# Softmax sums turned onto 128 partitions before they are inverted, with moved units and items, in a gated cross-attention and feed-forward block

**Profile.** The page is one execution under the profiler, slowest core; times in us unless marked ns, Lnnn a source line. Parts: engine busy times, 40 slices in busy tenths (PEclk is TensorE's granted clock), DMA queues, the critical chain, the costliest instruction groups (busy, mean ns, idle before and its releaser), DMA issues.

```text
span 457.0 us, 5330 instructions
## 1 busy us (share of the span) xinstructions
PE 427.1 (93%) x2008; PEld 332.5 (73%) x2008; DVE 290.3 (64%) x393; ACT 284.3 (62%) x279; POOL 174.4 (38%) x118
## 2 busy tenths in 40 slices
PE   4999888989999999999897999899799899999997
PEld 4999777666776776767665766465798798888875
DVE  3888565568776775885788876574659534533434
ACT  4455979299695778855966757699462379423010
POOL 5012034054771672926657526538363030400000
PEclk9999999989999999999999999899989999999999
DMA  8960102655543746328635308534854247330002
GB/s 285 312 186 1 47 23 70 228 149 147 201 111 118 226 176 181 115 85 274 251 76 234 89 6 286 201 107 126 294 173 140 68 159 257 138 129 10 0 1 92
DMA packets 20185, 65.95 MB, mean 144 GB/s; under 512 B 4784, under 2 KB 4784, under 8 KB 20160
## 3 DMA queue, kind: packets, MB, share of 16 engines
q1 hardware_dynamic: 20160, 65.61, 44.8%
HBM read 53.48 MB, written 12.09 MB: 143 GB/s over the span
## 4 chain that ended last, share of the span: by engine, by line
PE 62%; DVE 22%; DMA 6%; ACT 6%; issue 3%; SPq 1%; POOL 0%; DVEq 0%
PE bank L442 14%; PE bank L444 13%; PE bank L443 13%; PE bank L554 10%; DVE oS L801 7%; PE bank L520 4%; DVE negmax L789 3%; ACT code_in L667 3%; PE bank L540 3%; PE bank L536 3%; PE bank L537 3%; DMA qT_hi<-negmax 2%; DVE qT_hi L779 2%; DVE xres L771 1%; DMA wf_raw<-ffn_weights 1%
## 5 line engine op out<-in xcount | busy, mean ns | idle before, releaser
L667 ACT ACTIVATE code_in<-code_in 128x1536 f32<-128x1536 f32 (+1 forms) x112 | 165.9, 1484 | 1.3
L897 POOL TENSOR_TENSOR scale_in<-code_in,scale_in 128x1536 f32<-128x1536 f32 x14 | 50.0, 3570 | 117.3 <-ACT code_in L667 117.3
L554 PE MATMUL bank<-prob,v 128*97 128x512 f32 x192 | 91.7, 602 | 0.0
L789 DVE TENSOR_REDUCE negmax<-bank 128x1 fp32r<-128x768 f32 x64 | 61.1, 955 | 35.5 <-PE bank L520 35.2
L692 ACT ACTIVATE prob<-bank 128x1024 f32<-128x1024 f32 x48 | 48.6, 1013 | 39.0 <-PE bank L540 38.8
L442 PE MATMUL bank<-xT_hi,wf 128*128 128x256 f32 (+1 forms) x160 | 53.7, 336 | 3.9 <-DVE wf L758 3.3
L801 DVE RECIPROCAL oS<-oS 1x512 f32<-1x512 f32 x16 | 53.6, 3349 | 0.5
L520 PEld LDWEIGHTS bank<-kT_hi,qT_hi 96*128 96x128 f32 x128 | 36.9, 313 | 22.4 <-DVE negmax L789 12.2
L444 PE MATMUL bank<-xT_hi,wf 128*128 128x256 f32 (+1 forms) x160 | 53.1, 332 | 0.0
L443 PE MATMUL bank<-xT_lo,wf 128*128 128x256 f32 (+1 forms) x160 | 53.0, 332 | 0.0
L520 PE MATMUL bank<-kT_hi,qT_hi 96*128 96x512 f32 (+1 forms) x128 | 46.3, 444 | 6.6 <-DVE negmax L789 6.0
(11 more groups left out here) (102 smaller groups left out, 850.5 us busy)
## 6 DMA issues: line engine op xcount, KB each, us to landing
code_in<-in_codes SPq DMA_DIRECT2D x14, 768.0 KB, 6.7
scale_in<-in_absmax SPq DMA_DIRECT2D x28, 384.0 KB, 6.2
ffn_weights<-scale_in SPq DMA_DIRECT2D x14, 768.0 KB, 4.6
wf_raw<-ffn_weights SPq DMA_DIRECT2D x14, 768.0 KB, 4.9
wq_raw<-in_wq_t SPq DMA_DIRECT2D x24, 256.0 KB, 6.3
wo_raw<-in_wo_t SPq DMA_DIRECT2D x7, 768.0 KB, 7.8
rB<-softmax_sums SPq DMA_DIRECT2D x16, 192.0 KB, 3.2
ctx_raw<-in_ctx_t SPq DMA_DIRECT2D x8, 256.0 KB, 8.1
```

The lines of the kernel that those rows point to most:

```text
L554: mm = pe.matmul(bank[0:HD + 1, 6, :], v[b][:, t, g, :], prob[:, k % RING, a, :], start=t == 0, stop=t == KT - 1)
L667: act.activation(src.bitcast(F32), src if j == 0 else src.bitcast(F32), ACT.Prelu, bias=bias, scale=scale, alpha=alpha).then_inc(bent, 1)
L789: dve.tensor_reduce(negmax[:, n % 2, t:t + 1], bank[:, 4:6, :].rearrange("p a n -> p (a n)")[:, 0:KEYS], AX.X, ALU.max, negate=True).then_ ...
L897: pool.tensor_tensor(scale_in[:, i % 2, :], code_in[:, i % HELD, :].bitcast(F32), scale_in[:, i % 2, :], ALU.mult).then_inc(w_ready, 1)
```

**Starting point.**

| | us |
|---|---|
| median of 3 runs | 457.83 |
| lowest, highest | 456.56, 458.02 |
| the profiled execution, its own time | 459.06 |
| its span in the trace | 457.0 |
| busy TensorE matmul (PE) | 427.1 |
| busy VectorE (DVE) | 290.3 |
| busy ScalarE (ACT) | 284.3 |
| busy GpSimd (POOL) | 174.4 |

**Computes.**

```python
# x (2, 256, 512), ctx (2, 512, 512)
def attention(latents, context):
    hidden = concatenate([context, latents], axis=1)        # 768 keys
    q = latents @ Wq.T                                      # 16 heads of 96
    k, v = hidden @ Wk.T, hidden @ Wv.T                     # 4 heads of 96
    scores = einsum('bkgqd,bksd->bkgqs', q, k) / sqrt(96)
    out = einsum('bkgqs,bksd->bkgqd', softmax(scores), v)
    return out @ Wo.T
def ffn(x):
    Wg, Wu, Wd = [NF4_CODE[code] * absmax for each]         # 1792 x 512
    return (silu(x @ Wg.T) * (x @ Wu.T)) @ Wd.T
x = x + tanh(g_xattn) * attention(layernorm(x), ctx)
x = x + tanh(g_ffn) * ffn(layernorm(x))
```

**Patch.** The four tiles of a block's sums (one row of 512, partition 96) are turned by four TensorE transposes into four columns of bank 5 (columns 256 to 259), and VectorE inverts 128x4 numbers into a new tile `rden`, which is stored to memory in place of the row. The turn and the inversion stand one position after the copy (`INVERT_AT`); before, the inversion stood in the copy's position. TensorE waits before the turn for the copy, for the maxima that were read from the same bank, and for the inversion before. Output products `wo` stand one position later than before for the first six groups, and at the same positions for the last two; one `x2` moves from 33 to 34. The rounding of query weights stands one position later on ScalarE and GpSimd. The unit `k 3` moves from the end of the list of units into the list between the first block's maxima, whose order changes so that the first three between them are of 512 columns; some units change banks. The first chunk of key and value weights is loaded in two parts, the values' ahead of the context and the keys' behind it.

```diff
--- before.py
+++ after.py
@@ -69,8 +69,8 @@
 UNITS = [("v", t, t) for t in range(CT)] + [("k", j, CT + j) for j in range(OC)]
 UNITS += [("x", 0, 7), ("x", 1, 0), ("v", 4, 1), ("v", 5, 2), ("v", 6, 3), ("kx", 0, 4), ("kx", 1, 5), ("kx", 2, 6),
           ("vx", 0, 7), ("vx", 1, 0), ("x", 2, 1), ("x", 3, 2), ("v", 7, 3), ("q", 0, 4), ("q", 1, 5), ("q", 2, 6),
-          ("k", 3, 7)]
-LEAD_UNITS = [("k", 4, 0), ("k", 5, 1), ("kx", 3, 2), ("kx", 4, 3), ("kx", 5, 6), ("vx", 2, 7), ("vx", 3, 2)]
+]
+LEAD_UNITS = [("k", 3, 7), ("k", 4, 0), ("k", 5, 1), ("vx", 2, 2), ("vx", 3, 3), ("kx", 3, 6), ("kx", 4, 7), ("kx", 5, 2)]
 FIRST = CT + OC
 NU = len(UNITS) + len(LEAD_UNITS)
 UNIT_AT = {unit[:2]: u for u, unit in enumerate(UNITS + LEAD_UNITS)}
@@ -80,9 +80,9 @@
 Q_AT = {q: PERIOD * (q // OC - 1) + q % OC - (q // OC > 1) for q in range(OC, NQ)}
 ITEMS = [(at, 0, "q", q) for q, at in Q_AT.items()]
-WO_AT = [PERIOD * n + 13 - 4 * (n == GROUPS - 1) for n in range(GROUPS)]
+WO_AT = [PERIOD * n + 14 - (n == GROUPS - 2) - 5 * (n == GROUPS - 1) for n in range(GROUPS)]
 ITEMS += [(WO_AT[n] + r, 1, "wo", BR * n + r) for n in range(GROUPS) for r in range(BR)]
-ITEMS += [(33, 1, "x2", 0), (36, 1, "x2", 1), (53, 1, "x2", 2), (53, 2, "x2", 3)]
+ITEMS += [(34, 1, "x2", 0), (36, 1, "x2", 1), (53, 1, "x2", 2), (53, 2, "x2", 3)]
 ITEMS.sort()
 ITEM = {item[2:]: n for n, item in enumerate(ITEMS)}
@@ -98,10 +98,10 @@
 POSITIONS = NCH + NS
 MAX_AT = {0: (0, 1), 1: (2, 3), 2: ()}
-COPY_AT, NORM_AT = LATE = tuple(KC - 1 + LAG + i for i in (0, 3))
-CLOSE = dict(zip(LATE, (NCH, NCH + 2)))
-
-WQ_HI, WQ_LO = [[max(Q_AT[q] - lead, 0) if q in Q_AT else None for q in range(NQ)] for lead in (4, 3)]
+COPY_AT, INVERT_AT, NORM_AT = LATE = tuple(KC - 1 + LAG + i for i in (0, 1, 3))
+CLOSE = dict(zip(LATE, (NCH, NCH, NCH + 2)))
+
+WQ_HI, WQ_LO = [[max(Q_AT[q] - lead, 0) if q in Q_AT else None for q in range(NQ)] for lead in (3, 2)]
 def at_block(k, lead):
@@ -176,6 +176,7 @@
         gates = sb(fixed, "gates", [P, 2], F32)
         gate_tanh = sb(fixed, "gate_tanh", [P, 2], F32)
         negmax = sb(fixed, "negmax", [P, 2, TILES], F32R)
+        rden = sb(fixed, "rden", [P, 2, TILES], F32)
         code_in = sb(fixed, "code_in", [P, HELD, FW], I32)
         scale_in = sb(fixed, "scale_in", [P, 2, FW], F32)
@@ -232,6 +233,7 @@
         x_in = [sem(f"x_in{b}") for b in range(B)]
         g_in, wo_in = sem("g_in"), [sem(f"wo_in{i}") for i in range(2)]
         wkv_in = [sem(f"wkv_in{c}") for c in range(DC)]
+        k0_in = sem("k0_in")
         ctx_in = [sem(f"ctx_in{i}") for i in range(B * DC)]
         wq_in = [sem(f"wq_in{i}") for i in range(WQ_RING)]
         wf_in = [sem(f"wf_in{m}") for m in range(MT)]
@@ -249,7 +251,7 @@
         wf_hi, wf_lo, item_hi = sem("wf_hi"), sem("wf_lo"), sem("item_hi")
         mx_done, max_done, st_done, exp_done = sem("mx_done"), sem("max_done"), sem("st_done"), sem("exp_done")
         pv_done, o_copied, rden_done, o_normed = sem("pv_done"), sem("o_copied"), sem("rden_done"), sem("o_normed")
-        o_pieces = sem("o_pieces")
+        o_pieces, den_done = sem("o_pieces"), sem("den_done")
         bent, w_ready = sem("bent"), sem("w_ready")
         g_done, u_done, y_done = sem("g_done"), sem("u_done"), sem("y_done")
         sg_done, h_done, h_hi, h_lo, res_done = [sem(n) for n in ("sg_done", "h_done", "h_hi", "h_lo", "res_done")]
@@ -294,7 +296,8 @@
             if b:
                 return [ctx_part]
             cols = (slice(KV * HD, 2 * KV * HD), slice(0, KV * HD))
-            w_part = [(wkv[:, :, c, s], wkv_raw[:, 1, c, s], wkv_in[c]) for s in cols]
+            arrived = (wkv_in[c], wkv_in[c] if c else k0_in)
+            w_part = [(wkv[:, :, c, s], wkv_raw[:, 1, c, s], a) for s, a in zip(cols, arrived)]
             return [w_part[0], ctx_part, w_part[1]]
         def f32(ap):
@@ -381,7 +384,7 @@
                 sp.wait_ge(rden_done, n + 1)
                 if n >= 2:
                     sp.wait_ge(rB_in[n % 2], 16 * (n // 2))
-                sp.dma_start(sums[n % 2:n % 2 + 1], oS[HD:HD + 1, n % 2, :]).then_inc(sums_out[n % 2], 16)
+                sp.dma_start(sums[n % 2].rearrange("(p t) -> p t", t=TILES), rden[:, n % 2, :]).then_inc(sums_out[n % 2], 16)
             def spread_reciprocals(n):
@@ -389,8 +392,11 @@
                 sp.dma_start(rB[:, n % 2, :], sums[n % 2:n % 2 + 1].to_broadcast([HD, 512])).then_inc(rB_in[n % 2], 16)
             for c in range(DC):
-                sp.dma_start(wkv_raw[:, 1, c, :], wkv_t[c]).then_inc(wkv_in[c], 16)
+                first = slice(0 if c else KV * HD, 2 * KV * HD)
+                sp.dma_start(wkv_raw[:, 1, c, first], wkv_t[c, :, first]).then_inc(wkv_in[c], 16)
                 load_ctx(c, 0)
+                if c == 0:
+                    sp.dma_start(wkv_raw[:, 1, c, 0:KV * HD], wkv_t[c, :, 0:KV * HD]).then_inc(k0_in, 16)
                 if c == 1:
                     load_x(0)
             for c in range(DC):
@@ -408,9 +414,9 @@
                 load_wq(sp, q)
             put_row(0)
             for k in range(POSITIONS):
-                n = at_block(k, COPY_AT)
                 if k % KC == 1 and k // KC + 1 < BLOCKS:
                     put_row(k // KC + 1)
+                n = at_block(k, INVERT_AT)
                 if n is not None:
                     put_reciprocals(n)
                     spread_reciprocals(n)
@@ -515,6 +521,8 @@
                     pe.wait_ge(item_out, ITEM["q", OC * (n // 2) + OC - 1] + 1)
                 if TILES * n + t:
                     pe.wait_ge(max_done, TILES * n + t)
+                if n >= KC and t == 0:
+                    pe.wait_ge(rden_done, n - 2)
                 q = queries(n, qT[0], slice(0, HD)).rearrange("d (p t) -> d p t", t=TILES)[:, :, t]
                 for o, keys in ((bank[:, 4, :], slice(0, 512)), (bank[:, 5, 0:KEYS - 512], slice(512, KEYS))):
                     mm = pe.matmul(o, q, kT[b][0][0:HD, g, keys], start=True, stop=True)
@@ -555,6 +563,18 @@
                                    stop=t == KT - 1)
                 mm.then_inc(pv_done, 1)
+            def turn_sums(n):
+
+                pe.wait_ge(o_copied, n + 1)
+                pe.wait_ge(max_done, min(TILES * (n + 3), TILES * BLOCKS))
+                if n:
+                    pe.wait_ge(rden_done, n)
+                for t in range(TILES):
+                    mm = pe.transpose(bank[:, 5, 256 + t:257 + t],
+                                      oS[HD:HD + 1, n % 2, :].rearrange("d (p t) -> d p t", t=TILES)[:, :, t],
+                                      ident[HD:HD + 1, HD:HD + 1])
+                mm.then_inc(den_done, 1)
+
             def gate_up(t):
                 m, batches = STAGES[t]
                 cols = cols_of(t)
@@ -563,6 +583,8 @@
                     pe.wait_ge(item_out, ITEM["x2", BR * batches[0] + BR - 1] + 1)
                 if t == 0:
                     pe.wait_ge(max_done, TILES * BLOCKS)
+                if t == 1:
+                    pe.wait_ge(rden_done, BLOCKS)
                 if t >= 2:
                     pe.wait_ge(h_done, t - 1)
                 for part, done in ((0, g_done), (1, u_done)):
@@ -621,6 +643,9 @@
                         values(late)
                 if t >= 0:
                     gate_up(t)
+                n = at_block(k, INVERT_AT)
+                if n is not None:
+                    turn_sums(n)
                 if tiles:
                     leading_scores(following, tiles[0])
                 items(k, 0)
@@ -797,8 +822,10 @@
                 dve.tensor_copy(oS[:, n % 2, :], bank[0:HD + 1, 6, :]).then_inc(o_copied, 1)
             def invert_sums(n):
-                dve.wait_ge(o_copied, n + 1)
-                dve.reciprocal(oS[HD:HD + 1, n % 2, :], oS[HD:HD + 1, n % 2, :]).then_inc(rden_done, 1)
+                dve.wait_ge(den_done, n + 1)
+                if n >= 2:
+                    dve.wait_ge(sums_out[n % 2], 16 * (n // 2))
+                dve.reciprocal(rden[:, n % 2, :], bank[:, 5, 256:256 + TILES]).then_inc(rden_done, 1)
             def finish(r):
                 dve.wait_ge(y_done, NS + r)
```

**Effect.** The kernel now needs 1.2% more time.

The changed kernel takes 463.02 us (median of 22 runs, 459.19 to 466.83), the kernel before 457.92 us in the same comparison. The ratio is 1.0116 with a 95% interval of 1.0095 to 1.0137: slower by 5.1 us, outside the predicted range of 447 to 461.

A forecast was written before the change was run, and what follows sets the result against it. The prediction took TensorE to bound the attention stage. From 457.8 us it took off 11 given back by VectorE and 0.7 at the head, and added 8 for transposes: 454 us, range 447 to 461.

The forecast's parts named there:

- 11 us given back by VectorE: Attention stage: shorter reciprocals, smaller waits and less late starts give TensorE back 11 us of its 17.4 us idle time.
- 0.7 at the start: Head: fetching half of the first chunk's weights later brings the context part forward by about 0.7 us.
- 8 us of added transposes: Attention: 64 added transposes, 4 for each of 16 blocks, cost TensorE 8 us, all on the path.
- the longer units between the first maxima: First block of attention: they act on part of the same 6.0 us that TensorE waited for maxima.
- TensorE bounds the kernel: Attention stage, 50 to 330 us: TensorE is busy for 262.56 of 280 us, idle for 17.4, and so bounds it.
- The price of 0.12 us each: Turns in attention: with one moving column the weight load dominates, so each transpose was taken at 0.12 us.
- a net gain of 3 us: Attention: 11 us given back by VectorE set against 8 us of added transposes.
- The named way to a slower end: Turns: waits and exposed loads cost 1.1 us each, 18 in all, only 6.0 and 3.5 return: 466 us; slower overall 0.26.

**Why the prediction was wrong.**

The prediction said 454 us: 11 us given back by VectorE, 0.7 at the start, and 8 us of added transposes. The kernel took 463.0, where before it took 457.9.

**The main cause is the order of the first units, which the prediction had counted as part of a gain.** With that order alone put back the kernel took 458.9 us (ratio to before 1.003, interval 0.999 to 1.007), against 1.012 for the whole change: some 4 of the 5.1 us. The step that failed is the one by which the longer units between the first maxima only shorten TensorE's waits for maxima. They did that: ahead of the first value product these waits fell from 3.5 us with the old order to 1.4. But the unit that now stands between two maxima had stood between the last query projection and the scores that need those queries, and it had hidden ScalarE's and VectorE's eviction of them. Without it TensorE waits 3.4 us for that eviction, where it had waited 0.7. With the new order of the last units, a query projection also waits 2.9 us for its rounded weights, where it had waited 0.9.

With the one unit put back the kernel took 459.8 us (ratio 1.006, interval 1.003 to 1.009), so it accounts for some 2.5 of the 4 us. The traces say the same. The first value product starts at 88.2 us in the changed kernel, at 84.1 with this unit put back, at 82.6 with the whole old order and at 82.8 in the kernel before; behind it the kernels before and after take equally long (370.6 and 371.1 us to the last matmul). The step from 84.1 to 82.6 is the order of the last five units, each a single trace. With these five alone in their old order and the one unit still moved, the time stayed at 462.7 us.

Of the 3.4 us, much is not eviction at all. The chain that ends in the first scores, in the changed kernel (start, length):

```profile
46.76 1.48 ACT code_in L692
...
48.27 0.37 ACT qT_hi L703
...
48.65 0.37 ACT qT_hi L703
...
49.04 0.42 DVE qT_lo L773
```

ScalarE decodes feed-forward weights for 1.48 us between two evictions of 0.37 us. Moving this decode away was not tried.

**The clock was half of the price of the new order, or more.** The prediction had no term for it. Behind the stall of 3.4 us TensorE's granted clock was 0.50 for 6.8 us, its lower level of 1.2 GHz, while with the old order it stayed at 2.4 GHz there; the second wait, of 2.9 us, was followed by 3.4 us at 0.50. Ahead of the first value product the waits of the profile are 13.0 us in the changed kernel and 10.3 with the old order, so they explain 2.7 of the 5.7 us between these two traces. The other 3 us fall to the 10.2 us at half clock, which could cost up to 5.1. How long the low clock lasts is not fixed: in the trace with the turns left out the same two waits were followed by 3.4 and then 6.8 us. The profiled run of the changed kernel took 464.9 us, more than its median, at a mean clock of 0.981, with two more such stretches of 3.4 us behind the waits of 2.8 and 2.3 us near 242 and 261 us. Over all runs the mean clock was 0.985 with the change and 0.993 with the old order of units, which is 4 us of full-speed time, as large as the whole difference in time; how far above half the clock's part lies stays open. The Trainium skill's page "TensorE: Matmul & The Clock Gate" (Part 1) has the same two levels and says that activity is what releases the throttle; by that rule a gap of full idleness costs more than its length, and the trace agrees: 3.4 us of stall, then 6.8 us at half clock.

**That TensorE bounds the kernel, and that each transpose lies on the path, was right; the sum of 8 us was too low.** The 64 transposes with one moving column took 10.9 us. The price of 0.12 us each was right as the distance between their starts. What was left out is the way in and out: a turn of four holds the next matmul back by 0.67 us and not by 0.48. With the turns left out the kernel took 455.9 us, 7 us less than the whole change.

**The 11 us that VectorE was to give back were about right for the turn alone, partly by luck.** With the turn, the short inversion and the split first load in the kernel before, and no other move, the time was 458.0 us (ratio 1.002, interval 0.999 to 1.005). Its trace has 10.3 us of turns and yet TensorE's matmuls span 0.6 us less, so some 10.9 us came back: in waits, in short gaps, and about 1.5 of them in clock, which the prediction had not counted. Even so the turn gains nothing that could be told from the noise: it takes from the bounding engine what it gives back to it. The prediction's sum held a net gain of 3 us there, and with the start one of 3.7, that was not there even without the moves. This is the second step that failed: some 4 us of the miss of 9, and the order of the units is another 4.

**The rest.** The start came 0.9 us earlier, where 0.7 was put. The named way to a slower end, turns at 1.1 us each and 466 us in all, did not happen: the turns took 0.68 us each, and the waits were given back. The later places of output products, of one transpose of the second norm and of query rounding cost nothing that could be told: 458.9 us with them and the old units, 458.0 with neither, although the first two bring the two waits near 242 and 261 us. But the moves as a whole need the short inversion: with all of them kept and the sums inverted on one partition again the kernel took 482.4 us.

**What to carry to other kernels.**

Work that is moved into one gap is taken out of another: before a unit is moved, look at what its old place hid, here the eviction that the next matmuls needed. On an engine that is busy for 93% of the span, relief for another engine is worth the waits it ends. Small instructions on the busy engine are paid from start to start, with the way in and out, and not by the columns they move: here 0.12 us for one column, as much as for 256 columns in the projections. A stall of several microseconds on TensorE should be priced with the half-clock stretch behind it. A single trace shows where such stretches lie, but the clock has to be averaged over runs before it is put into a sum.

**What the runs showed of the hardware.**

- A reciprocal of 512 numbers on one partition took 3.35 us, one of 128x4 numbers 0.18 us.
- A transpose of a 1x128 float32 row into one column has a weight load of 0.21 us. Four in a row start 0.12 us apart, so their loads overlap, and hold the next matmul back by 0.67 us.
- Idle stretches of 3.4 and 2.9 us of TensorE were followed by 10.2 us at half clock in all, as 6.8 and 3.4 us in the changed kernel and as 3.4 and 6.8 us with the turns left out.
- The changed kernel's mean granted clock differed from run to run: its fastest run, of 459.2 us, had 0.995, the profiled one, of 464.9 us, 0.981.
- With the long inversion in the moved order, TensorE's mean granted clock was 0.74 between 230 and 275 us, where it idled for 18.6 us.
